# The first slab of a fused attention and feed-forward kernel in another order: loads, transposes and normalization

### What is the reference?

```python
def _layernorm(x, axis=-1, eps=1e-5):
    m = jnp.mean(x, axis=axis, keepdims=True)
    v = jnp.var(x, axis=axis, keepdims=True)
    return (x - m) / jnp.sqrt(v + eps)

# attention on r = layernorm(x), 16 heads of 64, one key and value head for all
q = jnp.einsum('bnd,hkd->bnhk', r, query_proj)
k = jnp.einsum('bmd,dk->bmk', r, key_proj)
v = jnp.einsum('bmd,dv->bmv', r, value_proj)
sim = jnp.einsum('bnhk,bmk->bnhm', q, k) / jnp.sqrt(64)
o = jnp.einsum('bnhm,bmv->bnhv', softmax(sim), v)
x = x + jnp.einsum('bnhv,dhv->bnd', o, output_proj)
# then x = x + ffn(layernorm(x)): project to 64, a relu network of 16 units for each, project back
```

### What was edited?

On TensorE the four tiles of the first slab become five steps: step s transposes tile s and then projects tile s - 1. ScalarE follows the same order. VectorE normalizes tile 2 before it takes the statistics of tile 3. GpSimd issues the value weights after tile 2's deviation instead of tile 0's, and the query weights 1 to 7 one tile later each. SyncE waits for tile i - 2 to land before it issues the load of tile i, for tiles 4 to 7.

```diff
@@ TensorE
-            for i in range(4):
-                te.wait_ge(nrm, i + 1)
-                if i >= 2:
-                    te.wait_ge(pta, i - 1)
-                view = side[i % 2][:, :].bitcast(BF16)
-                for j in range(DCH):
-                    r = te.transpose(view[:, j * 128:(j + 1) * 128], r1u[:, i % 2, j * 128:(j + 1) * 128],
-                                     identb[:])
-                r.then_inc(ptr, 1)
+            for step in range(5):
+                if step < 4:
+                    te.wait_ge(nrm, step + 1)
+                    if step >= 2:
+                        te.wait_ge(pta, step - 1)
+                    view = side[step % 2][:, :].bitcast(BF16)
+                    for j in range(DCH):
+                        r = te.transpose(view[:, j * 128:(j + 1) * 128],
+                                         r1u[:, step % 2, j * 128:(j + 1) * 128], identb[:])
+                    r.then_inc(ptr, 1)
+                i = step - 1
+                if i < 0:
+                    continue
                 if i < 3:
                     te.wait_ge(pta, i + 1)
                 else:
@@ VectorE
             ln_stats(v, 2)
+            ln_norm(v, 2)
             ln_stats(v, 3)
-            ln_norm(v, 2)
             ln_norm(v, 3)
@@ ScalarE
-            for i in range(4):
-                if i < 3:
-                    sc.wait_ge(ptr, i + 1)
-                    sc.activation(r1t[:, 0, :, i * 128:(i + 1) * 128],
-                                  side[i % 2][:, :].bitcast(BF16).rearrange("p (j t) -> p j t", t=128),
-                                  AF.Copy).then_inc(pta, 1)
-                sc.wait_ge(kmm, i + 1)
-                sc.activation(k2t[:, i * 128:(i + 1) * 128], kbank[i % 2], AF.Copy).then_inc(kev, 1)
+            for step in range(5):
+                if step < 3:
+                    sc.wait_ge(ptr, step + 1)
+                    sc.activation(r1t[:, 0, :, step * 128:(step + 1) * 128],
+                                  side[step % 2][:, :].bitcast(BF16).rearrange("p (j t) -> p j t", t=128),
+                                  AF.Copy).then_inc(pta, 1)
+                i = step - 1
+                if i >= 0:
+                    sc.wait_ge(kmm, i + 1)
+                    sc.activation(k2t[:, i * 128:(i + 1) * 128], kbank[i % 2], AF.Copy).then_inc(kev, 1)
@@ GpSimd
                 rstd_of(e, i)
-                if i == 0:
+                if i == 2:
                     e.dma_start(wvb[:], wv_d.rearrange("p (j m) -> p j m", m=64)).then_inc(wvl, 16)
-                if 1 <= i < NHP:
-                    e.dma_start(wqb[:, i], wq_d[i].rearrange("p (j m) -> p j m", m=128)).then_inc(wql[i], 16)
+                if 2 <= i <= NHP:
+                    e.dma_start(wqb[:, i - 1], wq_d[i - 1].rearrange("p (j m) -> p j m", m=128)
+                                ).then_inc(wql[i - 1], 16)
@@ SyncE
             for i in range(4, 8):
+                wait_x(e, i - 2)
                 e.dma_start(xt(i), xtile(i)).then_inc(xtl[i - 4], 16)
```

### What does the profiler show before the change?

One profiled execution on the slowest core, in us unless ns is written; L12 is line 12 of the kernel. 1 busy time (PEld: TensorE's weight loads), 2 busy tenths in 40 slices (PEclk: granted clock), 3 DMA queues, 4 the chain that ended last, 5 costly groups with the idle time before them and its releaser, 6 DMA issues.

```text
span 1026.6 us, 28721 instructions; the slowest of 8 cores (1020.9 to 1026.6 us)
## 1 busy us (share of the span) xinstructions
PE 928.4 (90%) x11712; PEld 496.3 (48%) x11712; DVE 358.1 (35%) x637; ACT 952.3 (93%) x1043; POOL 57.2 (6%) x131
## 2 busy tenths in 40 slices
PE   2799899999889999998989999998889998998895
PEld 1445555555444445544444445544444554454442
DVE  3524856662422121244302121235202325424215
ACT  1389799999999999999999999999999999999981
POOL 3201101110000000000000000000000000000000
PEclk9999999999999999999999999999999999999995
DMA  9400428220000000001200000000220000400101
GB/s 231 109 2 26 142 83 200 90 85 2 2 2 1 2 3 1 2 1 64 85 20 2 2 2 2 2 2 23 83 63 2 2 2 2 165 2 1 43 2 41
DMA packets 13406, 40.94 MB, mean 40 GB/s; under 512 B 3168, under 2 KB 3296, under 8 KB 13152
## 3 DMA queue, kind: packets, MB, share of 16 engines
q1 hardware_dynamic: 8208, 26.26, 7.8%
q0 software_dynamic: 4784, 12.32, 5.1%
q10 hardware_dynamic: 288, 0.52, 0.1%
HBM read 35.70 MB, written 8.39 MB: 43 GB/s over the span
## 4 chain that ended last, share of the span: by engine, by line
ACT 71%; PE 16%; issue 8%; DVE 3%; DMA 2%; POOL 0%; DVEq 0%; ACTq 0%; POOLq 0%
ACT ptu L810 70%; PE ob L457 5%; PE spa L658 3%; PE spb L658 3%; DMA wqb<-wq 2%; PE sdb L423 1%; PE sda L423 1%; PE sda L380 1%; DVE r1u L478 0%; PE sdb L402 0%; DVE r1t L504 0%; PE spb L691 0%; DVE lnst L468 0%; PE ob L622 0%; DVE lnst L469 0%
## 5 line engine op out<-in xcount | busy, mean ns | idle before, releaser
L810 ACT ACTIVATE ptu<-spa 128x1024 bf16<-128x1024 f32 x512 | 594.8, 1162 | 16.6 <-PE spa L658 16.4
L810 ACT ACTIVATE ptu<-spb 128x1024 bf16<-128x1024 f32 x512 | 596.2, 1164 | 4.7 <-PE spb L658 4.7
L457 PE MATMUL ob<-vab,ptu 128*128 128x65 bf16 x8192 | 409.1, 195 | 0.7 <-ACT ptu L810 0.5
L457 PEld LDWEIGHTS ob<-vab,ptu 128*128 128x128 bf16 x8192 | 298.4, 97 | 208.4 <-issue 208.4
L658 PE MATMUL spb<-qt,k2t 64*128 64x512 bf16 x1024 | 201.1, 380 | 30.6 <-ACT ptu L810 25.0
L658 PE MATMUL spa<-qt,k2t 64*128 64x512 bf16 x1024 | 201.3, 381 | 23.1 <-ACT ptu L810 16.5
L658 PEld LDWEIGHTS spb<-qt,k2t 64*128 64x128 bf16 x1024 | 63.4, 93 | 127.1 <-issue 108.1
L658 PEld LDWEIGHTS spa<-qt,k2t 64*128 64x128 bf16 x1024 | 62.6, 92 | 114.6 <-issue 95.2
L721 DVE TENSOR_TENSOR oacc<-oacc,ob 128x520 f32<-128x520 f32 x50 | 34.8, 696 | 77.8 <-PE ob L457 77.7
L830 POOL TENSOR_SCALAR lnve<-lnmv 128x1 f32<-128x1 f32 x48 | 13.0, 271 | 668.2 <-DVE lnmv L471 668.1
L423 PE MATMUL sda<-xtra,ot 128*128 128x512 bf16 x124 | 46.8, 379 | 0.0
(11 more groups left out here) (123 smaller groups left out, 488.4 us busy)
## 6 DMA issues: line engine op xcount, KB each, us to landing
xbuf<-x_own SPq DMA_DIRECT2D x28, 512.0 KB, 4.3
xbuf<-x_oth SPq DMA_DIRECT2D x16, 512.0 KB, 4.5
out<-xbuf POOLq DMA_DIRECT2D x14, 512.0 KB, 3.5
wqb<-wq POOLq DMA_DIRECT2D x8, 256.0 KB, 8.8
xtra<-x_own SPq DMA_DIRECT2D x4, 512.0 KB, 15.2
xtra<-wp POOLq DMA_DIRECT2D x1, 2048.0 KB, 18.6
boutbc_s<-boutbc SPq DMA_DIRECT2D x1, 512.0 KB, 9.5
out<-xbuf SPq DMA_DIRECT2D x2, 256.0 KB, 2.2
```

Of the source, the lines that this page charges most:

```text
L457: r = te.matmul(osum[:, hd, c * 65:(c + 1) * 65], ptu[:, g % NPT, hd * 512 + c * 128:hd * 512 + (c + 1) * 128], vab[:, a + i, :], start=(i ...
L810: sc.activation(ptu[:, g % NPT, :], sps[g % 2][:], AF.Exp, scale=0.125).then_inc(ex, 1)
```

### How fast was the old version?

| | |
|---|---|
| time, median of 3 runs | 1029.87 us (1029.39 to 1031.01) |
| the profiled execution: its time | 1028.18 us |
| its span on the slowest core | 1026.6 us (cores: 1020.9 to 1026.6) |
| ACT (ScalarE) busy | 952.3 us, 93% |
| PE (TensorE matmul) busy | 928.4 us, 90% |
| DVE (VectorE) busy | 358.1 us, 35% |
| POOL (GpSimd) busy | 57.2 us, 6% |
| granted TensorE clock, mean | 0.986 of full speed |

### Faster or slower?

Change in run time: -1.2%.

The changed kernel takes 1017.79 us (median of 4 runs, 1017.51 to 1018.29), against 1030.0 us for the kernel before in the same series. The ratio is 0.9881, 95% interval 0.9864 to 0.9898, so 10.5 to 14.0 us are gained, 12.2 by the medians. The forecast was 1022.8 us with 1018.5 as its low end: the direction is right, the size is not.

What follows compares the result with a forecast made beforehand. Exponentials bound the end, set by the first slab's scores, which wait for query weights and serial transpose, copy, projection. Scores 8 us sooner (3.7 weights, 4.5 transposes) less 1 gave 7 us: 1022.8 us, 8 in 10 between 1018.5 and 1026.5.

Steps and rivals of the forecast that it cites:

- the query weights 3.7 us sooner: First slab's loads: with input tiles 4 to 7 waiting, key weights land near 13.5 us, query weights near 16.3, 3.7 us sooner.
- 4.5 us from the transposes ahead: First slab on TensorE: four projection pairs at 1.66 us plus two transposes at 1.1, 8.9 us instead of 13.4.
- a term that it put at nothing: Behind the first slab: no clock term; the first scores' start passes to the end nearly one for one.
- the deduction: Value and second query weights: issued some 3 to 4 us later and needed 8 us sooner; 1 us taken off.
- normalizing tile 2 first has it ready in time: VectorE, first slab: normalizing tile 2 before tile 3's statistics has it ready by then; no separate size given.
- the way by which the change might have lost: Value weights land near 30 us, second query weights near 34; TensorE held, 1033 us; slower by over 0.2%: 0.04.

### Why was the prediction too small?

The forecast had three terms: the query weights 3.7 us sooner, 4.5 us from the transposes ahead, and 1 us off for the weights of the next work, 7.2 us in all. It named the right two causes. The step that failed first of all is the loads: 3.7 - 1 = 2.7 us forecast, and 5.0 us measured with nothing to take off. The second is a term that it put at nothing, TensorE's clock behind the first slab.

The two profiled executions, slowest core against slowest core, give the sum term by term. The first projection started 5.1 us sooner, the stretch to the first exponential was 4.9 us shorter (4.6 to the first scores), the clock behind it gave 2.4 us and took 1.9 back: 10.5 us, the difference of the spans. The miss of 3.3 us in this sum is 1.4 for the weights, 0.4 for the transposes, 1.0 for the deduction and 0.5 for the clock. On the mean of the eight cores the same terms are 5.0, 4.0, and 1.3 with 0.4 given back, 10.0 in all: the loads are the largest miss there too. The medians lie 12.2 us apart, 1.7 more than the spans, since the profiled execution of the old kernel was 1.8 us under its median; what made it so no run shows.

**The main cause.** Two parts of the change carry the 12.2 us as far as the runs can tell. Holding back the loads of input tiles 4 to 7, alone in the old kernel, gave 4.8 us (3.0 to 6.7). Transposing one tile ahead, alone in the old kernel, gave 5.8 us (4.0 to 7.6). Together they are 10.6 us, within the interval of the whole change (10.5 to 14.0), and taking the first out of the changed kernel cost 4.9 and 5.7 us in two runs, so the two parts add up within the noise. The changed kernel with the old issue places of the value and query weights took 1017.56 us, with VectorE's old order 1017.99 us, and as it is 1017.79 us: neither shows a gain by itself, and the two were not put back together.

**The weights sooner: right mechanism, mis-sized.** The forecast said 3.7 us for the first projection; it is 5.0 us on the mean of the cores (19.94 to 14.91 us). It had the key weights land at 13.5 us and the query weights, and with them the projection, 2.8 us later; on the slowest core the key weights landed at 13.0 us and the projection started 1.9 us later. So 0.5 us of its miss is the first load and 0.9 the second. On five of eight cores the query weights are not even what is waited for last: it is ScalarE's copy of the first transpose, which stands behind the key weights. The cause was tested: taking SyncE's waits out of the changed kernel put it back to 20.23 us and the time to 1022.7 and 1023.5 us. The key weights' 128 KB took 14.5 us to land with eight input tiles queued and 11.4 us with the later tiles held back. The Trainium skill ("DMA: Bandwidth & Descriptors", on queues, rings and completion order) says that a transfer engine takes turns between the queues that have work for it, a packet at a time. By that rule a weight load goes faster when the input queue is empty for part of the time, and the two landing times agree with it.

**The transposes ahead: right mechanism, right size by a cancellation.** The forecast was 8.9 us from the first projection to the first scores (its own terms give 8.84, and 13.4 us before); on the slowest core it is 8.8 us (14.91 to 23.70). Two errors cancel in that. It counted all matmuls at the 1.66 us per tile of the slow clock, while from 18.8 us on eight matmuls took 0.61 us and not 1.01. And it said that normalizing tile 2 first has it ready in time, but left out that tile 3's statistics then wait: TensorE stood 1.49 us for tile 3. With VectorE's old order there was no such wait and the first exponential came 1.1 us sooner (23.02 against 24.14 us, means of one execution each), with the same end. That the sum came out is luck. With the transposes ahead alone, where the weights come late and all tiles are long normalized, the stretch fell from 13.2 us to 7.6 (means), more than forecast.

**The term that was put at nothing: TensorE's clock.** The forecast moved the start of the scores and took everything behind it as unchanged. The key projection of the next slab took 3.29 us for its eight matmuls in the old kernel's slowest core and 1.67 us for the seven on record in the new one's (1.89 for eight on other cores). The rows of the granted clock show what differs, the old kernel first (columns: stretch, length, busy and count, granted clock as a share of 2.4 GHz, busy share of the transfer engines, GB/s):

```profile
46.00:48.00 2.00, 0.92 (x14) 1.00 0.68 118
48.00:50.00 2.00, 1.06 (x9) 0.89 0.00 0
50.00:52.00 2.00, 2.00 (x6) 0.50 0.03 8
```

and the changed kernel at the same work:

```profile
36.00:38.00 2.00, 0.69 (x10) 1.00 1.06 215
38.00:40.00 2.00, 1.44 (x7) 1.00 0.81 156
```

The granted clock falls to 0.50, which is 1.2 GHz, after a stretch in which TensorE was busy for about half of the time (0.92 and 1.06 of 2 us), and the projection takes the 3.29 us; in the changed kernel the same thin stretch is there (0.69 of 2 us on this core) and the clock stayed at 1.00 on seven of eight cores. Why it falls on one core and not on another at the same work, these runs do not show. In the first slab the row of the granted clock reads 1.00 throughout and doesn't show the slow level; the durations do (1.01 against 0.61 us for the same eight matmuls). On the slowest core the clock after the first exponential is 2.4 us of the gain (19.98 to 17.60 us to the restart). Of these 1.9 us are given back later, 1.5 of them in one more wait that grew from 4.82 to 6.29 us with the granted clock at 0.57 (98 to 101 us). In the profiled executions of all eight kernels this long wait is found on 13 of the 42 cores that kept the clock in the second slab, and on none of the 22 that lost it there: where the clock is kept in the second slab, part of what that gives can be lost again here.

**The slowest core gains more than the mean core.** The mean core's span went from 1024.1 us (six runs of the old kernel) to 1015.0 (four of the changed one), by 9.0 us, and the slowest core's from 1027.6 to 1016.3, by 11.2. In the old kernel five of eight cores took 14.1 us from the first projection to the first exponential and 20 us to the restart, two took 12.2 and 17.5, and one 10.9 and 17.5, with the same instructions. Extra matmuls in TensorE's wait for the weights brought all eight to 9.7 and 17.5 us, which shows the cause of the spread. The forecast was read from one core and knew nothing of this spread. The Trainium skill ("TensorE: Matmul & The Clock Gate", Part 1) says that the monitor which sets this clock runs free of the kernel's start, so the same kernel rises at different points from run to run. The page speaks of runs; here the cores of one execution differ, and that agrees with it: in the changed kernel eight matmuls take 0.61 us from 18.0 us on in one core, and in another 1.06 us as late as 23.3.

The clock is a part of the gain, but it isn't a separate one that can be had alone: the extra matmuls brought the restart forward by 5.4 us (52.27 to 46.86 us, means) and the time not at all (ratio 0.9994, 0.9977 to 1.0011). Over ten runs the mean core gained 1.0 us (1023.6 to 1022.6), but a quarter of the cores had a lower mean clock and were slower than before (1026.9 us), and the slowest core sets the time. In the profiled execution the three slowest cores also stood still for 2.3 to 2.4 us between 160 and 173 us, and the clock fell only at its end or behind it; the profile names no reason for the standstill. How much of the 12.2 us is the clock's therefore stays open; on the mean core the two working parts alone, 4.8 and 4.7 us of span, already add up to 9.5, more than the 9.0 of the whole change.

**The deduction.** The value and query weights, issued later and needed sooner, were to cost 1 us. The value weights landed at nearly the same moment as before (21.5 against 22.0 us) since their transfer took 5.7 us and not 11.8; neither the value projection at 25.68 us nor the queries of the second pair at 26.84 us waited for weights. Issuing them at the old places changed nothing (1017.56 us). So the way by which the change might have lost, value weights landing near 30 us, was far off.

### What carries over to other kernels?

When the first use waits for a small transfer, look at what is queued beside it: bulk loads that nobody needs yet can be held back by a wait on an earlier load, here for 4.8 us at no cost that the runs show. Matmul durations taken from a stretch at the low clock can be too long for a denser order (1.01 against 0.61 us here), and the code behind a change can run at another clock than before; read the durations, and all cores, before carrying "the rest is unchanged" into a sum. A local gain at one place, such as the extra matmuls here, has to be followed to the end of the span on every core. And where an engine is late and its clock is low in the same stretch, look which came first: near 162 us in the kernel with the extra matmuls it was a standstill, and the clock fell only at its end.

### What did the runs show of the hardware?

- The same program on eight cores had two lengths for the same stretch, 17.5 and 20 us, with the row of the granted clock at 1.00 or with 0.50 in a part of it. Eight 128x128 matmuls take 0.61 or 1.01 us.
- A granted clock of 1.00 at the start of a trace doesn't mean the high level: 1.01 us for eight matmuls was recorded under it.
- 80 extra matmuls on an idle TensorE at 12 us went with more low clocks later: 20 of 80 cores have a mean under 0.982, against 0 of 88; in the one trace of it the falls lie between 99 and 180 us.
- Over 64 traced cores, 22 had the clock fall in the second slab and none of them again near 100 us; 13 of the other 42 had it fall there.
- TensorE stood still for 2.3 to 2.4 us with no releaser in the profile, on 3 of 8 cores; on one of them the clock read 1.00 for the first 1.6 us of it and 0.50 right behind it.
- A 128 KB weight load took 14.5 us beside eight queued 512 KB input tiles and 11.4 us with four of them held back; another of the same size, issued at 10.3 and 15.8 us, took 11.8 and 5.7 us.
